# Tanh ahead of the squares on ACT, five buffers of their own, PE started on zeros, loads and order remade

**Trace summary.** How to read it: one execution, slowest core, us unless ns; L and a number is a source line. 1 busy time by engine, 2 the same in 40 slices (tenths; PEclk the granted TensorE clock), 3 DMA queues, 4 the chain that set the end, 5 groups by cost and what they waited for, 6 DMA issues and landing times.

```text
span 274.9 us, 6742 instructions
## 1 busy us (share of the span) xinstructions
PE 258.3 (94%) x2474; PEld 212.7 (77%) x2474; DVE 206.2 (75%) x607; ACT 134.5 (49%) x406; POOL 145.6 (53%) x206
## 2 busy tenths in 40 slices
PE   0499999999999999998989999999999999999996
PEld 0278978877779888896578878786968788798894
DVE  2635548988897868676588798977999787798963
ACT  1143328755553558444664763256545585553321
POOL 6217927773497239632289521992783177721331
PEclk9999999999999999999999999999999999999999
DMA  7999900000000000000000000000000000000001
GB/s 231 383 372 376 409 10 4 0 4 2 0 23 0 2 1 21 1 4 0 0 2 2 1 4 0 23 0 2 2 1 2 1 2 19 2 4 0 21 2 57
DMA packets 5936, 13.69 MB, mean 50 GB/s; under 512 B 1680, under 2 KB 3856, under 8 KB 5904
## 3 DMA queue, kind: packets, MB, share of 16 engines
q1 hardware_dynamic: 5488, 12.90, 12.7%
q10 hardware_dynamic: 416, 0.37, 0.5%
HBM read 12.22 MB, written 1.05 MB: 48 GB/s over the span
## 4 chain that ended last, share of the span: by engine, by line
PE 82%; DVE 4%; issue 2%; ACT 2%; POOL 0%; DVEq 0%; ACTq 0%
PE GU L832 25%; PE DN L843 13%; PE XY L865 5%; PE PT L926 5%; PE PT L938 5%; PE SC L915 4%; PE SC L908 4%; PE XY L1011 3%; PE XY L867 2%; PE TR L962 2%; PE XY L993 2%; PE XY L979 2%; PE TR L874 2%; PE XY L1017 1%; PE TR L950 1%
## 5 line engine op out<-in xcount | busy, mean ns | idle before, releaser
L832 PE MATMUL GU<-fxT,wff 128*128 128x128 f32 x640 | 79.4, 277 | 0.8 <-ACT fxT L471 0.5
L832 PEld LDWEIGHTS GU<-fxT,wff 128*128 128x128 f32 x640 | 75.2, 192 | 4.0 <-DVE fb L644 1.2
L843 PE MATMUL DN<-wff,fh 128*128 128x256 f32 x176 | 45.3, 389 | 0.3 <-POOL fh L400 0.2
L400 POOL TENSOR_TENSOR fh<-fb,coefx 128x256 f32<-128x256 f32 x44 | 33.5, 770 | 18.1 <-DVE fb L644 17.8
L843 PEld LDWEIGHTS DN<-wff,fh 128*128 128x128 f32 x176 | 30.9, 190 | 6.0 <-issue 1.7
L477 ACT ACTIVATE fth<-GU 128x256 f32<-128x256 f32 x40 | 15.4, 384 | 38.0 <-PE GU L832 37.8
L643 DVE SCALAR_TENSOR_TENSOR fb<-fth,GU 128x256 f32<-128x256 f32 x40 | 16.6, 416 | 10.2 <-ACT fth L477 9.9
L547 ACT ACTIVATE pS<-SC,nmax 128x128 f32<-128x128 f32 x64 | 18.2, 371 | 6.8 <-DVE nmax L721 6.7
L547 ACT ACTIVATE pS<-pS,nmax 128x128 f32<-128x128 f32 x64 | 20.3, 391 | 1.1 <-DVE nmax L711 0.9
L926 PE MATMUL PT<-consts,pS 128*128 128x128 f32 x128 | 19.4, 274 | 0.7 <-ACT oS L561 0.7
L405 POOL TENSOR_SCALAR msqk<-ssqk 128x2 f32<-128x2 f32 x8 | 1.6, 198 | 32.9 <-ACT s L500 32.8
(11 more groups left out here) (150 smaller groups left out, 554.7 us busy)
## 6 DMA issues: line engine op xcount, KB each, us to landing
wff<-wff_dram SPq DMA_DIRECT2D x11, 768.0 KB, 10.5
out<-xs SPq DMA_DIRECT2D x8, 128.0 KB, 1.7
wqkv<-wqkv_dram SPq DMA_DIRECT2D x1, 780.0 KB, 8.1
xs<-x_dram SPq DMA_DIRECT2D x3, 256.0 KB, 12.4
par<-par_dram SPq DMA_DIRECT2D x1, 512.0 KB, 8.9
par<-par_dram SPq DMA_DIRECT2D x1, 294.0 KB, 6.6
xs<-x_dram ACTq DMA_DIRECT2D x1, 256.0 KB, 7.3
mask<-mask_dram SPq DMA_DIRECT2D x1, 256.0 KB, 12.1
```

The costliest lines, as they stand in the source:

```text
L400: pool.tensor_tensor(heads(fh[:, m % 3], 2, P), heads(fb[:, m % 2], 2, P), coefx[:, t * P:(t + 1) * P].unsqueeze(1).broadcast_to([P, 2, P] ...
L832: mm = pe.matmul(gate_up(m)[:, (2 * g + a) * P:(2 * g + a + 1) * P], wff[:, 2 * i + a, (2 * g + k) * P:(2 * g + k + 1) * P], fxT[:, t, k * ...
L843: mm = pe.matmul(DN[:, 0:D], fh[:, m % 3, a * P:(a + 1) * P], wff[:, 2 * i + a, 2 * D:3 * D], start=(i == 0 and a == 0), stop=(i == NU - 1 ...
```

**Old kernel.**

- time, median of three runs: 276.05 us (275.83 to 277.79)
- the profiled execution, its own time: 276.66 us
- its span in the trace: 274.9 us
- TensorE busy (PE): 258.3 us, 94%
- VectorE busy (DVE): 206.2 us, 75%
- GpSimd busy (POOL): 145.6 us, 53%
- ScalarE busy (ACT): 134.5 us, 49%
- PE busy in 0 to 10 us: 1.35 us
- PE busy in 40 to 120 us: 79.96 of 80 us
- granted TensorE clock: 1.00 in every slice

**Task.**

```python
# x: (4, 256, 256) float32; ln = layer norm without weights
x = x + 0.5 * moe_ffn(ln(x))   # top 4 of 16 experts, inner width 176, silu(gate) * up, then down
x = x + mixer(ln(x))
x = x + 0.5 * moe_ffn(ln(x))
# the ffn routes 256 tokens only (2 x 128 indices): it acts on batch 0, the other batches pass through

def mixer(h):
    q, k, v = split(h @ Wqkv.T)
    # 16 heads of 16: rmsnorm of q and k, rope, causal softmax attention in a window of 128
    a = window_attention(rope(rmsnorm(q)), rope(rmsnorm(k)), v)
    # 4 heads of 64: silu of q, k, v, affine, normalised; two chunks of 128 tokens,
    # in each a gradient step on the fast weights w0, w1, w2 (rates = softplus(h @ lr_w.T + ...)),
    # and then the updated weights applied to q
    t = rmsnorm(fast_weights(silu(q) * s + o, silu(k) * s + o, silu(v), rates))
    return (a + t) @ Wo.T
```

**Patch.** On ACT the two tanh of step P2 come ahead of the two squares, and the wait that frees `th` is one on `silu_ready`. Five buffers that were shared get memory of their own: `rp2` (was in `th`), the squares' output `sqk` and `sqf` (both were `s2`), `aS` (was in `oS`) and `yS` (was `sqo`); the waits follow. PE multiplies a zeroed 128 x 128 tile by itself eleven times before it waits for the constants. `xs[:, 1]` moves from ACT's queue to second place on SP's, and `wqkv` to third, ahead of the first pair of `wff`; the large part of `par` goes behind the second pair. All four step lists are remade; on PE the first mixer tile's P1 leads, and its P4 follows one F where it followed three.

```diff
--- before.py
+++ after.py
@@ -79,31 +79,31 @@
 
 STEPS = {
     "pe": """
-        C G1 P1 P2 F F F D D F P4 D F F PR F D P3 S P1 F P2 S D D F T S Ta V P4 F T S D D V PR F D T S V G1
...
+        P1 C P2 G1 F P4 F F D D F D F PR F F P3 D P1 S P2 F S Ta D F D D S F T D D P4 V S Tb F Tc1 D G1 T
...
     "act": """
-        G1 CX P1 P2 F F F Q N F F P4 PR F F P3 P1 F P2 S F T Q Ta S V N F P4 E T S V PR F T S G1 S V Tc1 T
...
+        P1 CX G1 P2 Q F F F P4 F N PR F F F P3 P1 P2 F Ta E Q F S T N F S P4 V F Tc1 T Tc2 PR G1 S S P3 V P1
...
     "dve": """
-        C G G1 L L P1 P1 R P2 F F F N G F F N2 F F F S S Z P2 G1 F S Ta F K S F N S Tb FE N2 Tc1 L Tc2 P1 S
...
+        C L L P1 G G G1 R P2 F F F N G1 F N2 F P1 F F S Z P2 F S Ta F K S F N Tb F Tc1 S Tc2 N2 FE L L P1
...
     "pool": """
-        R G L L P2 F F Q F NR N F F F G P2 F F Q NR F Ta F F N L Tc2 F L P2 Q F NR Ta N F F Tc2 F F P2 Q F
...
+        R L L G G P2 Q F F F NR N F F F F P2 Q F F Ta F NR F N Tc2 L L P2 Q F F Ta NR F F N Tc2 F F P2 Q F F
...
 }
 
 
@@ -128,6 +128,7 @@
 
 LATE = (4,)
 EARLY = 6
+WARM = 11
 
 KV_FREE = [max([m + 1 for m in range(n) if KV_SLOT[ORDER[m][0]] == KV_SLOT[ORDER[n][0]] and ORDER[m][0] != ORDER[n][0]],
                default=0) for n in range(NT)]
@@ -175,6 +176,8 @@
         coef_e = sb("coef_e", [P, 2, E, P // E])
         coefx = sb("coefx", [P, 2 * P])
 
+        warm = sb("warm", [P, P])
+
         fst = sb("fst", [P, 2, 6])
         fmv = sb("fmv", [P, 2, 2])
         fve = sb("fve", [P, 2])
@@ -197,13 +200,14 @@
         th = sb("th", [P, 3 * D])
         qks = sb("qks", [P, 2 * D])
         rp1 = sb("rp1", [P, 2 * D])
-        rp2 = th[:, 0:2 * D]
+        rp2 = sb("rp2", [P, 2 * D])
+        sqk = sb("sqk", [P, D])
         rope = qks
         s2 = sb("s2", [P, 2 * D])
         s2v = sb("s2v", [P, 2, D])
         f1 = rp1
         f2 = par[:, 0:2 * D]
-        sqf = s2
+        sqf = sb("sqf", [P, 2 * D])
         ss8 = sb("ss8", [P, 2 * NH])
         nrm = sb("nrm", [P, 2 * NH])
         inv8 = sb("inv8", [P, 3, 2 * NH])
@@ -227,7 +231,7 @@
 
         rinv = sb("rinv", [P, H])
         oS = sb("oS", [P, 512])
-        aS = oS[:, 0:D]
+        aS = sb("aS", [P, D])
 
         ta = sb("ta", [P, D])
         si = sb("si", [P, D])
@@ -243,7 +247,8 @@
         ss4 = sb("ss4", [P, NH])
         ms4 = sb("ms4", [P, NH])
         r4 = sb("r4", [P, NH])
-        ttw, yS = sqo, sqo
+        ttw = sqo
+        yS = sb("yS", [P, D])
         yT = sb("yT", [P, DK, P])
 
         GU = bank("GU")
@@ -267,6 +272,7 @@
         l_wff = [sem(f"l_wff{i}") for i in range(FT // 2)]
         stored = sem("stored")
 
+        warm_ready = sem("warm_ready")
         zeroed, ones_ready, trig_ready = sem("zeroed"), sem("ones_ready"), sem("trig_ready")
         coef_ready, coefx_psum, coefx_ready = (sem(n) for n in ("coef_ready", "coefx_psum", "coefx_ready"))
 
@@ -329,12 +335,14 @@
         @block.sync
         def _(sp):
             sp.dma_start(xs[:, 0], x_d[0].rearrange("(t p) d -> p t d", p=P)).then_inc(l_x[0], 16)
+            sp.dma_start(xs[:, 1], x_d[1].rearrange("(t p) d -> p t d", p=P)).then_inc(l_x[1], 16)
+            sp.dma_start(wqkv[:], wqkv_d).then_inc(l_wqkv, 16)
             sp.dma_start(wff[:, 0:2, :], wff_d[:, 0:2, :]).then_inc(l_wff[0], 16)
             sp.dma_start(par[:, 0:NEARLY], par_d[0:NEARLY].partition_broadcast(P)).then_inc(l_norm, 16)
-            sp.dma_start(wqkv[:], wqkv_d).then_inc(l_wqkv, 16)
-            sp.dma_start(par[:, NEARLY:], par_d[NEARLY:].partition_broadcast(P)).then_inc(l_par, 16)
             for i in range(1, FT // 2):
                 sp.dma_start(wff[:, 2 * i:2 * i + 2, :], wff_d[:, 2 * i:2 * i + 2, :]).then_inc(l_wff[i], 16)
+                if i == 1:
+                    sp.dma_start(par[:, NEARLY:], par_d[NEARLY:].partition_broadcast(P)).then_inc(l_par, 16)
                 if i == 3:
                     sp.wait_ge(zeroed, 3)
                     for h in range(NH):
@@ -424,11 +432,11 @@
                         pool.wait_ge(trig_ready, 1)
                     pool.tensor_tensor(rp1[:], qks[:], cosw[:, t], ALU.mult)
                     src = qks[:].rearrange("p (h k d) -> p h k d", k=2, d=8)
-                    dst = rp2.rearrange("p (h k d) -> p h k d", k=2, d=8)
+                    dst = rp2[:].rearrange("p (h k d) -> p h k d", k=2, d=8)
                     tab = sinw[:, t].rearrange("p (h k d) -> p h k d", k=2, d=8)
                     pool.tensor_tensor(dst[:, :, 0], src[:, :, 1], tab[:, :, 0], ALU.mult)
                     link(pool.tensor_tensor(dst[:, :, 1], src[:, :, 0], tab[:, :, 1], ALU.mult))
-                    pool.tensor_tensor(rope[:], rp1[:], rp2, ALU.add).then_inc(rope_ready, 1)
+                    pool.tensor_tensor(rope[:], rp1[:], rp2[:], ALU.add).then_inc(rope_ready, 1)
                 elif kind == "Ta":
                     s = n % 2
                     pool.wait_ge(grads_ready, n + 1)
@@ -458,7 +466,6 @@
                 act.wait_ge(act_chain, links[0])
 
             act.dma_start(consts[:], consts_d).then_inc(l_consts, 16)
-            act.dma_start(xs[:, 1], x_d[1].rearrange("(t p) d -> p t d", p=P)).then_inc(l_x[1], 16)
             for step in SCHEDULE["act"]:
                 kind, n = step[0], step[1] if len(step) > 1 else 0
                 if kind == "CX":
@@ -494,15 +501,12 @@
                     act.activation(zin[:, s], Y[:, D:D + 3 * NH], ACT.Copy).then_inc(qkv_sb, 1)
                     act.wait_ge(qkv_sb, n + 1)
                     if n >= 1:
-                        act.wait_ge(f_ready, n)
-                        act.wait_ge(ss8_ready, n)
-                    link(act.activation(s2[:, 0:D], qks[:, 0:D], ACT.Square, accum_out=ssqk[:, s, 0:1]))
-                    act.activation(s2[:, D:2 * D], qks[:, D:2 * D], ACT.Square, accum_out=ssqk[:, s, 1:2])\
-                       .then_inc(ss_ready, 1)
-                    if n >= 1:
-                        act.wait_ge(rope_ready, n)
+                        act.wait_ge(silu_ready, n)
                     act.activation(th[:, 0:512], qks[:], ACT.Tanh, scale=0.5)
                     act.activation(heads(th[:, 512:768], H, HD), kv_heads(b, t), ACT.Tanh, scale=0.5).then_inc(th_ready, 1)
+                    link(act.activation(sqk[:], qks[:, 0:D], ACT.Square, accum_out=ssqk[:, s, 0:1]))
+                    act.activation(sqk[:], qks[:, D:2 * D], ACT.Square, accum_out=ssqk[:, s, 1:2])\
+                       .then_inc(ss_ready, 1)
                 elif kind == "E":
                     act.wait_ge(z_ready, n + 1)
                     if n:
@@ -517,6 +521,8 @@
                        .then_inc(qk_scaled, 1)
                 elif kind == "N":
                     act.wait_ge(f_ready, n + 1)
+                    if n:
+                        act.wait_ge(ss8_ready, n)
                     act.activation(sqf[:], f2, ACT.Square).then_inc(sqf_ready, 1)
                 elif kind == "P3":
                     act.wait_ge(fT_psum, n + 1)
@@ -557,7 +563,7 @@
                     u = step[2]
                     act.wait_ge(pv_done, n * NUNIT + u + 1)
                     if n >= 1 and u == 0:
-                        act.wait_ge(y_ready, n)
+                        act.wait_ge(o_psum, n)
                     act.activation(oS[:, u * P:(u + 1) * P], PT[:, 0:P], ACT.Copy).then_inc(oS_ready, 1)
                 elif kind == "Ta":
                     act.wait_ge(ta_psum, n + 1)
@@ -569,7 +575,7 @@
                 elif kind == "Tc2":
                     act.wait_ge(oi_psum, n + 1)
                     if n >= 1:
-                        act.wait_ge(yT_psum, n)
+                        act.wait_ge(y_ready, n)
                     act.activation(sqo[:], Y[:, 0:D], ACT.Square).then_inc(sqo_ready, 1)
                 elif kind == "O2":
                     act.wait_ge(yT_psum, n + 1)
@@ -584,6 +590,7 @@
                 ins.then_inc(dve_chain, 1)
                 dve.wait_ge(dve_chain, links[0])
 
+            dve.memset(warm[:], 0.0).then_inc(warm_ready, 1)
             for step in SCHEDULE["dve"]:
                 kind, n = step[0], step[1] if len(step) > 1 else 0
                 if kind == "C":
@@ -733,10 +740,12 @@
                     dve.wait_ge(ttw_ready, n + 1)
                     o = TR[:].rearrange("p (h w) -> p h w", w=2 * HD)
                     link(dve.reciprocal(rinv[:], o[:, :, HD]))
-                    dve.tensor_tensor(heads(aS, H, HD), o[:, :, 0:HD], spread(rinv[:], H, HD), ALU.mult)\
+                    dve.tensor_tensor(heads(aS[:], H, HD), o[:, :, 0:HD], spread(rinv[:], H, HD), ALU.mult)\
                        .then_inc(attn_ready, 1)
                     dve.wait_ge(attn_ready, n + 1)
-                    dve.tensor_tensor(yS[:], aS, ttw[:], ALU.add).then_inc(y_ready, 1)
+                    if n:
+                        dve.wait_ge(yT_psum, n)
+                    dve.tensor_tensor(yS[:], aS[:], ttw[:], ALU.add).then_inc(y_ready, 1)
                 elif kind == "O3":
```

(37 more changed lines are left out.)

**Effect.** Faster: a run takes 1.6% less time than it did.

The changed kernel takes 272.08 us (median of four runs, 271.44 to 273.13) where the kernel before takes 275.94 us: a ratio of 0.984, with a 95% interval of 0.982 to 0.987. That is 3.9 us less. The profiled executions differ by more: the span goes from 274.9 to 269.5 us, because the profiled one is the fastest of the four, and that of the kernel before (276.66 us) lies above its median. Their spans are 269.5, 269.7, 270.7 and 271.2 us, and the first two have a mean granted clock of 0.999 and 1.000, the others of 0.994. In a span of 270 us, 0.006 of the clock is some 3 us at the lower level, which the trace prints as 0.50 (an estimate: 0.006 of 270 us, divided by the half of the clock that is missing).

A forecast was written before the change was run, and what follows sets the result against it. TensorE, almost without a gap from its first projection on, was taken to set the time. 276.05 - 2.8 (start) - 2.2 (clock) + 1.0 (P4 stall) - 0.8 (rest) = 271.25 us, range 268.8 to 274.2 us.

The forecast's parts named there:

- The start: minus 2.8 us.: First projection on TensorE: batch 1's statistics at 5.8 us instead of 8.52, the projection at 9.0 us; minus 2.8 us.
- The zeros give back 2.2 of 2.7 us of slow clock.: First projection: zeros lift most of 2.7 us lost at 1.2 GHz, some lost again in the pause; minus 2.2 us.
- P4 behind one unit stalls for 1.0 us.: First tile on TensorE: silu some 3 us after the projection, against one unit of 1.9 us; plus 1.0 us.
- The rest of the order: minus 0.8 us.: Remaining reordering: worth one wait as long as TensorE's longest from 40 us to the end; minus 0.8 us.

**Why the prediction was right.**

The prediction was 271.2 us, between 268.8 and 274.2 us; 272.08 us was measured. The main cause of the gain is the new order of the loads, together with step lists that take batch 1 first: the first projection starts at 8.00 us where it started at 11.80 us. With only the loads put back as they were it started at 12.31 us, and the kernel took 276.73 us, 4.6 us more than the changed kernel and as much as the kernel before (276.71). The new loads, the zeros and the turned heads of the lists alone, in the old kernel, took 274.08 us. The second cause is the remade rest of the lists, worth some 2 us. How the first part divides between the loads and the turned heads was not tried.

- "The start: minus 2.8 us." Right in its mechanism, small in its size. Batch 1's statistics began at 4.91 us, not at the 5.8 that were assumed, and the projection at 8.00 us: minus 3.8 us. In five traces with the new loads it started at 8.00 to 8.96 us, in three with the old ones at 10.78 to 12.31. But the feed-forward's first transposition, which used to lie ahead of the projection, now lies behind it with its wait (10.73 to 11.58 us), and takes 0.9 us of this back; the prediction did not see it.
- "The zeros give back 2.2 of 2.7 us of slow clock." This is the term that was mis-sized. In the profiled execution the two halves of the projection took 1.98 and 1.07 us instead of 3.78 and 1.87, 2.6 us less. But without the zeros the changed kernel took 272.89 us, only 0.8 us more, and that with overlapping intervals. The clock is not held in every execution, as the prediction allowed for: with the zeros and the new loads the first half took 1.98 us in one trace and 3.14, 3.39 and 3.43 us in three others, behind pauses of 1.4 to 2.0 us, against 2.98 us without zeros. By the Trainium skill, "TensorE: Matmul & The Clock Gate", "What's actually happening", the same kernel can have a different number of slow multiplications in each run; the four executions of the changed kernel, with mean clocks of 1.000, 0.999 and twice 0.994, agree. And what the clock wins is largely swallowed behind it: with P4 moved back behind three units and a first half of 3.43 us, PE was 1.13 us behind the changed kernel at the first D, but 0.43 us at the sixth unit and 0.3 us in the span.
- "P4 behind one unit stalls for 1.0 us." It stalled for 1.6 us, because the silu ended 4.3 us after the projection (15.19 us against 10.89), not 3. ScalarE copies the feed-forward's input first, from 11.15 us, and comes to the projection's output 0.5 us after its end. VectorE is at the rope's tables and the scaling until 14.2 us, 0.8 us after the last tanh. Moving P4 behind three units did not make the kernel faster beyond its interval (271.69 us).
- Not in the sum: waits of 0.7 us for the feed-forward weights. The lead of 5.5 us at the first unit is 3.1 us at the sixth. In the first 27 us the chain runs through SP's queue, with twelve small loads issued from 8.43 to 19.08 us ahead of most of the wff pairs, and the unit that starts at 26.95 us starts when its pair has landed. So what was gained earlier than that is partly swallowed. Whether the small loads or the amount of data holds the pairs was not tried; from 10 to 26 us the DMA engines were busy without a break.
- "The rest of the order: minus 0.8 us." Too little, and more than a wait. From the sixth unit on the lead grows from 3.1 to 5.4 us. In the dense stretch from there to PE's last instruction PE is idle for 3.08 us instead of 3.83 and busy for 236.79 us instead of 238.69, of which 0.44 us are the transposition done earlier: 2.2 us together. In eight traces this stretch is 242.1 to 242.2 us with the old lists and 239.6 to 239.9 us with the remade ones, whatever the loads and the zeros are. The five buffers and tanh show no gain of their own: with the zeros, the loads and the heads of the lists in the old kernel the time was 274.08 us, with the buffers and tanh on top 274.74 us. The remade lists without the buffers were not run. How the 2.2 us divide among the moves stays open: some 1.5 us of it are busy time, with no wait beside it in the trace.

The sum by the two traces is -3.8 + 0.9 - 2.6 + 1.6 + 0.7 - 2.2 = -5.4 us, for a span that fell by 5.4 us. By the medians the gain is 3.9 us. Why the other executions of the changed kernel are longer than the profiled one is not settled: those of 270.7 and 271.2 us have the lower mean clock, 0.994, but with P4 later the executions at 0.994 (269.8 and 270.2 us) are hardly longer than those at 0.999 (269.5 and 269.8), and in the trace without the zeros a load issued 2 us later held PE as long as the slow clock did. The forecast of 4.8 us less came close in part by luck: a clock term that was too large and a list term that was too small nearly cancel.

**What to carry to other kernels.**

Where one engine is full from its first long instruction to the last, look at what lets that instruction start; the order of the loads can be worth more than any wait behind it (here 3.8 us at the start, against a longest wait of 0.8 us from 40 us on). Follow the gain to the next point at which a load releases the engine, since what was won before it may be swallowed there: here twelve small loads in the same queue, most of them at 0.6 us of issue, stood ahead of the large ones, with the DMA engines busy at the same time. Compare long stretches of the dense part over several kernels: that is how the effect of the lists shows apart from the start. And work that only keeps the clock up was worth little here: it brought nothing over a pause of 6 us, and over pauses of one to two microseconds the first projection ran at full speed in one trace of four.

**What was not expected of the hardware.**

- The column of the granted clock printed 1.00 for the kernel before in 12 to 16 us, where four matmuls of 128x512 took 3.78 us against 1.88 us later. With the zeros ahead of them and a slow projection (the kernel with the old loads) it printed 0.50 for the same 3.78 us. So a clock of 1.00 ahead of the first dense work is no evidence; the durations are. The Trainium skill, "TensorE: Matmul & The Clock Gate", "Seeing it yourself", warns that the trace's clock events are at times unreliable; these two rows agree.
- The same 22 passes over zeros (eleven multiplications, two passes each) took 5.06, 4.78, 4.61, 4.61, 4.23 and 4.06 us in six traces. In the trace with 5.06 us the clock held through the pause of 1.0 us and the projection ran at full speed; in the others the projection's first half took 3.14 us or more.
- The remade lists made PE's busy time in the dense stretch some 1.5 us shorter for the same matmuls: 236.6 to 236.8 us in four traces, against 238.3 in four with the old lists. Over the whole span the 176 matmuls of 128x256 into DN took 44.7 us in each of the four, instead of 45.1 to 45.3. What in the order does this was not found.
